# A fused transformer block on eight cores: the work ahead of the first attention's second unit put in another order

**Profile.** One profiled execution on the slowest core, in us unless ns is written; L12 is line 12 of the kernel. 1 busy time (PEld: TensorE's weight loads), 2 busy tenths in 40 slices (PEclk: granted clock), 3 DMA queues, 4 the chain that ended last, 5 costly groups with the idle time before them and its releaser, 6 DMA issues.

```text
span 157.7 us, 2774 instructions; the slowest of 8 cores (156.2 to 157.7 us)
## 1 busy us (share of the span) xinstructions
PE 140.0 (89%) x960; PEld 87.1 (55%) x960; DVE 110.3 (70%) x310; ACT 92.6 (59%) x221; POOL 47.6 (30%) x89
## 2 busy tenths in 40 slices
PE   6898979999999798899994959999999898889980
PEld 2264747677566463564652735777777546456330
DVE  5699776757656338667899995887997514766592
ACT  7354775768856743452662652797884794345330
POOL 7214365565625911301000133141370310130000
PEclk9999999999999999999996895999999999999997
DMA  1820000000000000000000000000000000000101
GB/s 51 260 87 0 0 0 4 2 6 2 0 0 0 4 0 0 0 4 0 0 2 0 0 0 0 4 0 0 2 4 0 0 4 0 2 0 4 33 0 33
DMA packets 1822, 2.01 MB, mean 13 GB/s; under 512 B 144, under 2 KB 1424, under 8 KB 1808
## 3 DMA queue, kind: packets, MB, share of 16 engines
q1 hardware_dynamic: 1808, 1.83, 3.9%
HBM read 1.57 MB, written 0.26 MB: 12 GB/s over the span
## 4 chain that ended last, share of the span: by engine, by line
PE 60%; DVE 23%; ACT 8%; issue 4%; POOL 2%; DVEq 0%; POOLq 0%
PE ps L417 7%; PE ps L366 7%; PE ps L226 7%; PE ps L398 6%; DVE rmax L574 5%; PE ps L379 4%; ACT probs L499 3%; PE ps L740 2%; PE ps L395 2%; PE ps L784 2%; PE ps L770 2%; PE ps L776 2%; POOL rstd L260 2%; DVE qk L555 2%; DVE stats L242 2%
## 5 line engine op out<-in xcount | busy, mean ns | idle before, releaser
L499 ACT ACTIVATE probs<-ps 128x384 f32<-128x384 f32 (+1 forms) x64 | 33.4, 542 | 16.4 <-PE ps L398 8.3
L574 DVE TENSOR_REDUCE rmax<-ps 128x2 f32<-128x512 f32 (+1 forms) x56 | 36.5, 685 | 9.1 <-PE ps L370 4.7
L226 PE MATMUL ps<-zeros_h 128*128 128x512 bf16 x104 | 32.2, 417 | 1.4 <-POOL zeros_h L157 1.4
L651 POOL TENSOR_TENSOR km<-qk,const_in 96x512 fp32r<-96x512 f32 (+1 forms) x13 | 16.0, 1233 | 30.9 <-DVE qk L555 18.7
L366 PE MATMUL ps<-km,qk 96*128 96x512 f32 x56 | 23.1, 464 | 0.9 <-DVE rmax L574 0.3
L260 POOL TENSOR_TENSOR rstd<-veps,minus_half 128x2 f32<-128x2 f32 x8 | 5.7, 718 | 50.4 <-DVE veps L255 50.3
L417 PE MATMUL ps<-probs,vx 128*32 128x256 f32 (+1 forms) x256 | 17.8, 358 | 1.0 <-DVE probs L590 1.0
L398 PE MATMUL ps<-qk,km 128*128 128x256 f32 x64 | 14.3, 323 | 0.7 <-ACT probs L499 0.7
L226 PEld LDWEIGHTS ps<-zeros_h 128*128 128x128 bf16 x104 | 9.2, 107 | 10.1 <-issue 5.6
L379 PE MATMUL ps<-const_in,mw 128*32 128x128 f32 x64 | 10.8, 296 | 4.1 <-DVE mw L582 4.0
L398 PEld LDWEIGHTS ps<-qk,km 128*128 128x128 f32 x64 | 10.7, 200 | 6.2 <-issue 2.5
(11 more groups left out here) (132 smaller groups left out, 257.9 us busy)
## 6 DMA issues: line engine op xcount, KB each, us to landing
wf_in<-weights_f SPq DMA_DIRECT2D x1, 436.0 KB, 6.0
wb_in<-weights_b SPq DMA_DIRECT2D x1, 389.0 KB, 6.4
X<-x_in SPq DMA_DIRECT2D x2, 128.0 KB, 3.6
wa_in<-weights_a SPq DMA_DIRECT2D x1, 256.0 KB, 3.9
y_out<-X SPq DMA_DIRECT2D x2, 128.0 KB, 2.1
causal_in<-causal SPq DMA_DIRECT2D x1, 128.0 KB, 4.3
const_in<-const SPq DMA_DIRECT2D x1, 66.5 KB, 3.0
```

Source lines behind the costliest of these rows:

```text
L226: nc.tensor.matmul(S["ps"][0:rows, bank, :], S["zeros_h"][:, 0:rows], S["zeros_h"][:], start=True, stop=True)
L499: act.activation(probs[:, u % 2, i, 0:cols], ST[i % 2][:, 0:cols], ACT.Exp, scale=scale).then_inc(S["ex"], 1)
L574: dve.reduce_max(rmax[:, u % 2, t, heads], MX[n % 3][:, 0:cols].rearrange("p (i k) -> p i k", k=keys), AX).then_inc(S["red"], 1)
L651: pool.tensor_tensor(km[0:SL, g, 0:n, :], qk[0:SL, g, 1, :].bitcast(F32).unsqueeze(1).broadcast_to([SL, n, T]), S["const"]["head_rows"][0: ...
```

**Timings so far.**

| what | before |
|---|---|
| median of the runs | 159.38 us |
| the profiled execution: its time, its span on the slowest core | 159.46 us, 157.7 us |
| busy share of the span: PE, DVE, ACT, POOL | 89%, 70%, 59%, 30% |
| shares of the chain that ended last: PE, DVE, ACT, issue, POOL | 60%, 23%, 8%, 4%, 2% |
| 8 to 13 us: PE, DVE, ACT, POOL busy | 5.00, 4.68, 3.45, 1.79 us |
| 13 to 17 us | 3.58, 3.71, 0.55, 0.49 us |
| 17 to 21 us | 4.00, 2.61, 3.95, 1.76 us |
| 21 to 25 us | 3.06, 3.47, 2.26, 2.47 us |
| 25 to 31 us | 5.71, 4.15, 4.51, 3.07 us |
| granted TensorE clock, 8 to 41 us | 1.00 of full speed |

**Reference program.**

```python
x = x + _L0_attn_a_ref(_layernorm(x, axis=-1), L0_attn_a_w_qkv, L0_attn_a_w_out)
x = x + _L0_ffn_ref(_layernorm(x, axis=-1), ...)
x = x + _L0_attn_b_ref(_layernorm(x, axis=-1), ...)
x = x + _L0_ffn_ref(_layernorm(x, axis=-1), ...)

# _L0_attn_a_ref: x is 16 x 256 x 128
q, k, v = jnp.split(jnp.einsum('btc,fc->btf', x, w_qkv), 3, axis=-1)
...
att = jnp.einsum('bhqd,bhkd->bhqk', q, k) * scale
att = jnp.where(causal[None, None], att, -jnp.inf)
att = jax.nn.softmax(att, axis=-1)
y = jnp.einsum('bhqk,bhkd->bhqd', att, v)
...
return jnp.einsum('btc,fc->btf', y, w_out)
```

**Patch.** In the first attention, TensorE's list from the first unit's maxima to the end of that unit is written anew (`first_of_all` in place of `first_maxima` and `unit(0, 0)`), with fewer products on zeros. VectorE takes the first unit's maxima ahead of the second batch's statistics, and masks the last two heads of the third unit's keys, which ScalarE did. ScalarE masks the fourth unit's keys after the second exponential of unit 1, no longer after the last of unit 0, and takes the high parts of unit 4 behind the last exponential of unit 1. GpSimd masks the second unit's keys ahead of the second batch's root.

```diff
--- before.py
+++ after.py
@@ -564,6 +564,15 @@
                                      S["const"]["head_rows"][0:SL, i:i + 1], None, ALU.mult)
         last.then_inc(S["kmr"], 1)
 
+    def mask_last_heads_dve(B, g):
+        dve = nc.vector
+        dve.wait_ge(S["lo"], 2 * (G * B + g) + 1)
+        dve.wait_ge(S["kmr2"], G * B + g)
+        for i in range(pool_heads(B), HG):
+            last = dve.tensor_scalar(km[0:SL, g, i, :], qk[0:SL, g, 1, :].bitcast(F32),
+                                     S["const"]["head_rows"][0:SL, i:i + 1], None, ALU.mult)
+        last.then_inc(S["kmr2"], 1)
+
     def maxima(B, g, j):
         dve, u, n = nc.vector, G * B + g, piece_number(B, g, j)
         t, heads, keys = pieces(B)[j]
@@ -639,6 +648,7 @@
         t = X[:, 2 * (B % NB):2 * (B % NB) + 2, :]
         dve.tensor_tensor(t, TAIL[:, 0:T].rearrange("p (t d) -> p t d", t=2), t, ALU.add).then_inc(S["res"], 1)
 
+    step.mask_last_heads_dve = mask_last_heads_dve
     step.low_x, step.low_parts, step.mask_k_dve, step.maxima, step.spread_maxima = low_x, low_parts, mask_k_dve, maxima, spread_maxima
     step.keep_causal_dve, step.copy_v_dve, step.copy_o_dve, step.copy_yT_dve = keep_causal_dve, copy_v_dve, copy_o_dve, copy_yT_dve
     step.normalise, step.add_residual = normalise, add_residual
@@ -1046,20 +1056,25 @@
             att.scores(B, 3, 3)
             att.times_v(B, 2)
 
-        def first_maxima(p):
-            B = NB * p
-            att.scores_for_max(B, 0, 2)
-            busy(2, 2)
-            if p:
-                att.scores_for_max(B, 0, 3)
-                busy(2, 4)
-            else:
-                att.scores_for_max(B, 1, 0)
-                att.scores_for_max(B, 1, 1)
-            att.turn_max(B, 0)
-            att.make_qk(B, 2, banks[2])
-            if p == 0:
-                att.scores_for_max(B, 1, 2)
+        def first_of_all():
+            for j in range(3):
+                att.scores_for_max(0, 0, j)
+            att.make_v(0)
+            busy(6, 2)
+            att.turn_max(0, 0)
+            att.scores_for_max(0, 1, 0)
+            att.scores_for_max(0, 1, 1)
+            att.scores(0, 0, 0)
+            att.make_qk(0, 2)
+            att.scores(0, 0, 1)
+            att.scores_for_max(0, 1, 2)
+            att.turn_x(1)
+            att.scores(0, 0, 2)
+            att.turn_max(0, 1)
+            att.make_qk(0, 3)
+            att.scores(0, 0, 3)
+            for j in range(3):
+                att.scores_for_max(0, 2, j)
 
         def first_unit(B):
 
@@ -1145,12 +1160,8 @@
         att.make_qk(0, 0, banks[0])
         busy(6, 2)
         att.make_qk(0, 1, banks[1])
-        busy(6, 4)
-        att.make_v(0)
-        att.scores_for_max(0, 0, 0)
-        att.scores_for_max(0, 0, 1)
-        first_maxima(0)
-        unit(0, 0)
+        busy(6, 1)
+        first_of_all()
         second_unit(0)
         for u in range(2, UNITS - 2):
             unit(0, u)
@@ -1224,8 +1235,7 @@
             att.exponentials(B, g, 1)
             if u == 0:
                 att.copy_xh(B + 1)
-                att.mask_k_act(*n2)
-            if p and u == 1:
+            if u == 1:
                 att.mask_k_act(*n2)
             if u == 2:
                 high_parts(*inside)
@@ -1242,11 +1252,11 @@
                 att.copy_yT_act(B - 1)
             if b == 1 and g == 3:
                 ff.copy(0)
-            if u == 1:
+            if p and u == 1:
                 high_parts(*at_end)
             att.exponentials(B, g, 3)
-            if u == 0:
-                att.mask_k_act(*inside)
+            if p == 0 and u == 1:
+                high_parts(*at_end)
             if at_end and u > 1:
                 high_parts(*at_end)
             if u == 1:
@@ -1299,8 +1309,8 @@
         att.high_parts(0, 0, banks[0])
         att.mask_k_act(0, 0)
         att.high_parts(0, 1, banks[1])
+        att.mask_k_act(0, 1)
         att.copy_v_act(0)
-        att.mask_k_act(0, 1)
         att.max_row(0, 0)
         for u in range(UNITS):
             unit(0, u)
@@ -1350,6 +1360,7 @@
                     att.maxima(*n1, j)
                 att.spread_maxima(*n1)
                 att.low_parts(*n2)
+                att.mask_last_heads_dve(*n2)
                 att.low_x(B + 1)
             if u == 2:
                 att.low_parts(*inside)
@@ -1430,11 +1441,15 @@
         att.low_parts(0, 0, banks[0], (1,))
         att.mask_k_dve(0, 0)
         att.low_parts(0, 0, banks[0], (0,))
+        att.low_parts(0, 1, banks[1], (1,))
+        att.maxima(0, 0, 0)
+        att.low_parts(0, 1, banks[1], (0,))
+        att.maxima(0, 0, 1)
+        att.maxima(0, 0, 2)
+        att.spread_maxima(0, 0)
         dve.wait_ge(S["x1_in_sem"], 16)
         ln.sums(before_norm(0, 1), 1)
         ln.moments(before_norm(0, 1))
-        att.low_parts(0, 1, banks[1])
-        maxima(0, 0)
         att.maxima(0, 1, 0)
         att.maxima(0, 1, 1)
         norm_before(0, 1)
@@ -1526,8 +1541,8 @@
         pre.clear()
         ln.root(before_norm(0, 0))
         pre.low_parts(pool, "a", (0,), 1)
+        att.mask_k_pool(0, 1)
         ln.root(before_norm(0, 1))
-        att.mask_k_pool(0, 1)
         for u in range(UNITS):
             unit(0, u)
         pre.low_parts(pool, "b", (1,))
```

**After the run.** Slower: a run takes 0.75% more time than it did.

The kernel after takes 160.86 us (median of 4 runs, 160.45 to 160.94) where the kernel before takes 159.47 us (159.19 to 159.69): ratio 1.0075, 95% interval 1.0044 to 1.0106. It is slower by 1.4 us, outside the forecast range.

A forecast was written before the change was run, and what follows sets the result against it. Bound: the ramp's chain from VectorE's maxima over TensorE and ScalarE to the next unit, which sets when TensorE's long unbroken stretch starts. Earlier maxima and a removed wait against later pieces and masking summed to 0.2 us later, 159.6 us, range 158.8 to 160.3.

The forecast's parts named there:

- The direction: Whole program: slower given chance 0.40, within 0.2% 0.31, faster 0.29.
- The forecast's 0.2 us: Unit 1: the next piece of maxima needs masking now behind two exponentials, about 23.5, so starts some 0.2 us later.
- Earlier first maxima: Ramp start: statistics go behind the three reductions, so first maxima turn at about 14.1, not 14.79, 0.7 us earlier.
- Pieces of scores behind the turn: Second unit: last piece at 16.8, not 16.14; reduction about 17.3, not 16.69; third unit's low parts 18.2, not 17.93.
- Masking on VectorE hidden: VectorE, third unit's keys: added masking, 0.6 us, mostly hides behind the fourth unit's queries and keys.
- The wait of unit 1 taken away: Unit 1: its scores' 0.94 us wait goes, as ScalarE's 0.91 us masking no longer stands ahead of the exponentials.
- The rival, in which the third unit's chain has slack: Third unit's chain: the removed 0.94 us counts nearly whole, time 158.5 us; chance given for faster 0.29.
- The premise that no engine is full in this ramp: Ramp before TensorE's long unbroken stretch at about 28.5 us: no engine full; a chain between engines sets the stretch's start.

**Why the prediction was wrong.**

The forecast was 159.6 us, 0.2 us slower, with a range up to 160.3; measured were 160.86 us against 159.47, 1.4 us slower. The direction held, the size did not, and the direction is in part luck. The forecast's 0.2 us stood for the fourth unit's keys, which ScalarE now masks behind two exponentials. A kernel that keeps this, with the masking of the third unit's keys and three pieces of scores put back, still waits 0.87 us for those keys and yet takes the time of before (0.9991).

The main cause of the measured outcome: the change puts three things on the one chain that leads over VectorE to the third unit's scores: the masking of two heads on VectorE, two pieces of the second unit's scores behind the turn of the first maxima, and that unit's last piece behind the first unit's scores. They lengthen the chain by 1.06 us on cores that compare (second batch's values at 31.39 in place of 30.33 us). Taking them back brought the quickest cores at full clock from 157.1 us to 156.6 (masking of two heads back on ScalarE), to 156.3 (also two pieces of scores ahead of the first turn) and to 155.8 (also the last piece ahead of the first unit's scores), where before has 156.0. The time came back with them, from 1.0075 to 0.9991 of before.

- Earlier first maxima. Expected was a turn at 14.1 in place of 14.79 us; it came at 14.30. The gain is real, 0.49 us, but in the changed order it reaches only the first exponentials (16.21 in place of 16.93); the third unit's low parts came 0.52 us late. With the pieces of scores and the masking put back, these low parts came at 17.70 us, 0.23 us ahead of before.
- Pieces of scores behind the turn. The mechanism was right, the term too small: 16.8 us was expected for the second unit's last piece, measured 16.95; its reduction at 17.3, measured 17.52; the third unit's low parts at 18.2, measured 18.45, so 0.52 us later than before and not 0.27. Putting the first two pieces ahead gave 0.3 us, the third another 0.5.
- Masking on VectorE hidden. This is the step that failed. 0.6 us for two heads was taken, and that it hides behind the fourth unit's queries and keys. Measured were 1.20 us, from 19.35 to 20.55, and the third unit's first piece waited for it (20.81, with the wait put down to the masking). Masked on ScalarE again, the piece came at 20.39 and the quickest cores ended 0.5 us sooner. So 0.93 us at this piece (20.81 in place of 19.88) are 0.51 us from the low parts and 0.42 us from the masking. An estimate from these rows: at 0.61 us the masking would have ended at 19.96, ahead of 20.39, and would have been hidden; its length failed, not its place.
- Why it was so long. Two operations of the same kind and shape took 0.61 us together earlier in the same trace, with GpSimd idle; at 19.35 GpSimd was masking (to 19.99) and then selecting on SBUF tiles, and the two took 0.78 and 0.50 us. The Trainium skill, page "SBUF — State Buffer", section "Who interferes with whom", says that VectorE and GpSimd share a port pair, that a `tensor_scalar` can need it, and that the later of the two then waits for the other's whole instruction. The trace agrees with that, 1.20 against 0.61 us. From GpSimd's side a run shows it: with the masking moved off VectorE, GpSimd's two selects took 0.77 us in place of 0.88. No run here moved GpSimd's work away, so how much of the 1.20 us is the sharing is read from rows and not isolated. The trace of before already had a warning: the small operation that spreads the maxima takes 0.17 us with GpSimd idle and 0.42 us beside GpSimd's selects.

```profile
17.42 0.17 DVE L582 TENSOR_SCALAR mw<-rmax 128x8 f32<-128x8 f32 x1
...
23.49 0.42 DVE L582 TENSOR_SCALAR mw<-rmax 128x8 f32<-128x8 f32 x1
...
22.76 1.48 POOL L660 TENSOR_SCALAR_AFFINE_SELECT probs<-probs 128x256 f32<-128x256 f32 x4
```

- The wait of unit 1 taken away. The 0.94 us for which that unit's scores waited became 0.35 us, and as expected that was worth nothing by itself: the fourth unit's piece then waits 0.86 us for the masking behind the exponentials. This piece was forecast 0.2 us late and was 1.01 us late, of which 0.93 us stood at the third unit's piece already.
- The rival, in which the third unit's chain has slack and the time falls to 158.5 us, is excluded: what was lost ahead of that unit, 0.93 us, was still there 10 us later, 1.06 us.
- The premise that no engine is full in this ramp does not fit the busy times of before: TensorE, its products on zeros included, was busy for all of 8 to 13 and 17 to 21 us. Little hung on it, as nine of those products could be left out of the kernel before at no cost (159.55 us, 0.9994 of before).

The clock looked like the other half of the answer, because five of eight cores fell to half clock in the ramp. With products on zeros in the waits no core of the profile did, and the program took 160.95 us all the same, its cores falling some 60 us later instead.

Between the 1.1 us of the quickest cores and the 1.4 us of the medians 0.3 us is left; 1.1 us lies inside the interval of the ratio (0.7 to 1.7 us). Late weights may be in it: on cores on which ScalarE began on them at 6.21 us, the third unit's first piece came 1.07 us late (21.09 in place of 20.02) and not 0.93. The half clock in the ramp is not needed for it, as with the products added the same 0.3 us is left (1.0086 of before, 157.1 us on the quickest cores). No run isolates it.

**What to carry to other kernels.**

When work moves forward on one engine, follow what it pushes back on the next chain as well: an earlier first result is worth what reaches the chain that ends last. Here 0.49 us at the first maxima became a loss of 0.52 us at the third unit's low parts, and a gain of 0.23 us once the pieces of scores stood ahead again. Price an operation from a row in which the same neighbours run, not from one in which they are idle; here the same masking cost twice as much beside a busy GpSimd. A free slot that an engine fills while it waits for another is worth keeping: with two pieces of scores behind the turn of the first maxima TensorE waited 1.18 us there, with the two ahead of it 0.18 us, and the turn came no later (14.30 and 14.29 us).

**What the runs showed of the hardware that was not expected.**

TensorE's half clock did not vanish when its waits in the ramp were filled: it moved from 24 to 32 us to 84 to 104 us. What it costs in the ramp can be read from two cores of the kernel after that were equal until then (first turn at 14.30 on both): the second batch's values came at 32.95 us on the one at 0.67 between 24 and 28 us, at 31.39 on the one at full clock, 1.56 us; at the end they stood only 0.6 us apart (158.7 and 158.1), as the second had its fall later. The Trainium skill, page "TensorE: Matmul & The Clock Gate", section "What's actually happening", says that the engine's own recent activity decides between the two levels. The run with added products agrees for the ramp: fuller TensorE (3.64 to 3.83 us busy of the 4 from 21 to 25 us, after 2.52 to 2.82), full clock on eight of eight cores. Which cores of one kernel fall there is not told by that busy time: after, it was 2.52 us on a core that fell and on one that did not.

The first weights land at times that differ from core to core by over 1 us (5.66 to 6.83 us after), and late ones hold the first maxima up in both orders. Before, ScalarE began on them at 5.58, 6.12, 6.21 and 6.29 us on four cores, and the first maxima were turned at 14.80, 14.85, 14.95 and 15.03. After, 5.66, 6.21, 6.44 and 6.83 us gave 14.30, 14.58, 14.82 and 15.19. So the new order's gain at this turn is 0.50 us on cores with early weights and 0.37 us on cores with weights at 6.21. Judged on a core with early weights alone, the order looks better than it is for the slowest core.
